# Attention on one core: q and k groups and closing steps moved to other halves, scores issued in pairs

## What was changed

- The q and k groups of sequences 0 to 8 ("alone") go to halves 1, 3, 7, 11 on PE, 1, 4, 8, 12 on ACT, 1, 5, 9, 13 on DVE, all through bank `ma`; v is made in half 4 on PE.
- Scores of these sequences are issued two rounds at a time, in even halves: rounds half - 2 and half - 1, the four matmuls alternating between the two rounds. Round r is thus issued one or two halves earlier than before; DVE and ACT keep their halves.
- For "relaxed" sequences (alone, and not the last of their group: 0, 1, 2, 4, 5, 6, 8) the closing steps lie apart: ACT `attn_oT` 7, PE `attn_proj` 8, DVE `attn_add` 9, ACT `rstd` 10, DVE `prep_norm` 11, PE `prep_xnT` 12 and ACT 13, PE `prep_logits` 14, DVE `prep_top` 15.
- The steps of v have semaphores of their own.

```diff
-        GROUP_HALVES = range(1, 1 + HG)
-        V_HALF = 5
+        QK_HALVES = {"pe": (1, 3, 7, 11), "act": (1, 4, 8, 12), "dve": (1, 5, 9, 13)}
...
+        def alone(b):
+
+            return b < SCAN_FIRST
+
+        def qk_groups(b, half, engine):
+
+            return [g for g in range(HG) if half == (QK_HALVES[engine][g] if alone(b) else 1 + g)]
+
+        def relaxed(b):
+
+            return alone(b) and not last_of_group(1, b)
+
+        def rounds_scored(b, half):
+
+            if alone(b):
+                return [r for r in (half - 2, half - 1) if half % 2 == 0 and r in rounds]
+            return [r for r in (round_of(half),) if r in rounds]
...
-        def qk_bank(g):
-
-            return (ma, mp)[g % 2]
+        def qk_bank(b, g):
+
+            return ma if alone(b) else (ma, mp)[g % 2]
...
-                    if half == 6 and at is not None:
+                    if at is not None and half == (7 if relaxed(at) else 6):
                         attn_oT(at)
...
-                    if half == 8 and at is not None:
+                    if at is not None and half == (10 if relaxed(at) else 8):
                         rstd(prep_act[1], prep_dve[1], at, p_mv, p_lv, p_rs)
...
-                    if half == 7 and at is not None:
+                    if at is not None and half == (9 if relaxed(at) else 7):
                         attn_add(at)
                         prep_stats(1, at)
...
                 elif n - 1 in head:
-                    pe.wait_ge(*attn_dve.at("qk2", head[n - 1]))
+                    pe.wait_ge(*attn_dve.at("qk3", head[n - 1]))
...
                 if g == 0:
                     pe.wait_ge(*attn_act.at("xnT", b))
+                elif alone(b):
+                    pe.wait_ge(*attn_dve.at(f"qk{g - 1}", b))
                 elif g == 1:
                     mp_free(n)
...
-            def attn_v(b):
-                pe.wait_ge(*attn_dve.at(f"qk{HG - 1}", b))
+            def attn_v(n, b):
+                if alone(b):
+                    mp_free(n)
+                else:
+                    pe.wait_ge(*attn_dve.at(f"qk{HG - 1}", b))
                 token_products(mp, a_xnT, wv_s, attn_pe, "v")
...
+            def attn_scores(b, rs):
+
+                for r in rs:
+                    if r % HG == 0:
+                        pe.wait_ge(*attn_dve.at(f"qk{r // HG}", b))
+                    if user_before(b, r):
+                        before, last = user_before(b, r)
+                        pe.wait_ge(*attn_act.at(f"exp{last}", before))
                 for c in range(T):
-                    last = pe.matmul(sc[round_bank(b, r)][:, c * L:(c + 1) * L], qk[rows, g, 0, c * P:(c + 1) * P], qk[rows, g, 1, :],
-                                     start=True, stop=True)
-                last.then_inc(*attn_pe.done(f"score{r}"))
+                    for r in rs:
+                        g, j = r // HG, r % HG
+                        rows = slice(32 * j, 32 * j + 3 * DH)
+                        last = pe.matmul(sc[round_bank(b, r)][:, c * L:(c + 1) * L], qk[rows, g, 0, c * P:(c + 1) * P], qk[rows, g, 1, :],
+                                         start=True, stop=True)
+                        if c == T - 1:
+                            last.then_inc(*attn_pe.done(f"score{r}"))
...
-                    if a is not None and round_of(half) >= 0:
-                        attn_score(n, a, round_of(half))
-                    if at is not None and round_of(half) + HALVES in rounds:
-                        attn_score(n, at, round_of(half) + HALVES)
+                    if a is not None and rounds_scored(a, half):
+                        attn_scores(a, rounds_scored(a, half))
+                    if at is not None and rounds_scored(at, half + HALVES):
+                        attn_scores(at, rounds_scored(at, half + HALVES))
```

More of the change, by code:

```diff
@@ L319, in moe_hybrid_kernel @@
                          Progress(sem("attn_out_act"), ["oT"]))
-        attn_pe = Parts(Progress(sem("attn_qk_pe"), ["xnT"] + [f"qk{g}" for g in range(HG)] + ["v"]),
+        attn_pe = Parts(Progress(sem("attn_qk_pe"), ["xnT"] + [f"qk{g}" for g in range(HG)]),
+                        Progress(sem("attn_v_pe"), ["v"]),
                         Progress(sem("attn_score_pe"), [f"score{r}" for r in rounds]),
@@ L763, in attn_qk @@
                 for n in range(2):
-                    last = act.activation(qk[:, g, n, :], qk_bank(g)[:, n * L:(n + 1) * L], ACT.Identity, bias=bqk_m[:, g, n:n + 1],
+                    last = act.activation(qk[:, g, n, :], qk_bank(b, g)[:, n * L:(n + 1) * L], ACT.Identity, bias=bqk_m[:, g, n:n + 1],
                                           scale=copy_rows[:, LOW_COPY[n]:LOW_COPY[n] + 1])
@@ L862, in phase @@
                         attn_xnT(a)
-                    if half in GROUP_HALVES and a is not None:
-                        attn_qk(a, half - 1)
+                    for g in qk_groups(a, half, "act") if a is not None else []:
+                        attn_qk(a, g)
                     if half == 2 and c is not None:
@@ L887, in phase @@
                         scan_R(c)
-                    if half == 11 and at is not None:
+                    if at is not None and half == (13 if relaxed(at) else 11):
                         prep_xnT(1, at)
@@ L960, in attn_qk @@
                 for n in range(2):
-                    last = dve.scalar_tensor_tensor(out=qk[:, g, n, :], in0=qk_bank(g)[:, n * L:(n + 1) * L],
+                    last = dve.scalar_tensor_tensor(out=qk[:, g, n, :], in0=qk_bank(b, g)[:, n * L:(n + 1) * L],
                                                     scalar=bqk_s[:, g, n:n + 1], in1=qk[:, g, n, :].bitcast(F32), op0=ALU.add,
@@ L1186, in phase @@
                         scan_stats(c)
-                    if half in GROUP_HALVES and a is not None:
-                        attn_qk(a, half - 1)
+                    for g in qk_groups(a, half, "dve") if a is not None else []:
+                        attn_qk(a, g)
                     if half == 3 and c is not None:
                         scan_norm(c)
-                    if half == V_HALF and a is not None:
+                    if half == 5 and a is not None:
                         attn_v(a)
@@ L1201, in phase @@
                         attn_stats(head[n + 1])
-                    if half == 9 and at is not None:
+                    if at is not None and half == (11 if relaxed(at) else 9):
                         prep_norm(1, at)
@@ L1215, in phase @@
                         attn_norm(head[n + 1])
-                    if half == 13 and at is not None:
+                    if at is not None and half == (15 if relaxed(at) else 13):
                         prep_top(1, at)
@@ L1302, in attn_qk @@
                 for w in range(2):
-                    last = pe.matmul(qk_bank(g)[:, w * L:(w + 1) * L], wqk_s[:, g, w, :], a_xnT[:], start=True, stop=True)
+                    last = pe.matmul(qk_bank(b, g)[:, w * L:(w + 1) * L], wqk_s[:, g, w, :], a_xnT[:], start=True, stop=True)
                 last.then_inc(*attn_pe.done(f"qk{g}"))
-            def attn_v(b):
-                pe.wait_ge(*attn_dve.at(f"qk{HG - 1}", b))
-                token_products(mp, a_xnT, wv_s, attn_pe, "v")
[L1310 to L1318, removed]
-                for c in range(T):
-                    last = pe.matmul(sc[round_bank(b, r)][:, c * L:(c + 1) * L], qk[rows, g, 0, c * P:(c + 1) * P], qk[rows, g, 1, :],
-                                     start=True, stop=True)
-                last.then_inc(*attn_pe.done(f"score{r}"))
+            def attn_v(n, b):
[3 more added lines that the diff above has]
+                    pe.wait_ge(*attn_dve.at(f"qk{HG - 1}", b))
+                token_products(mp, a_xnT, wv_s, attn_pe, "v")
+            def attn_scores(b, rs):
[5 more added lines that the diff above has]
+                        pe.wait_ge(*attn_act.at(f"exp{last}", before))
+                for c in range(T):
+                    for r in rs:
[5 more added lines that the diff above has]
+                            last.then_inc(*attn_pe.done(f"score{r}"))
             def attn_oT(n, b):
@@ L1494, in phase @@
                         attn_xnT(n, a)
[L1495 to L1498, removed]
+                    for g in qk_groups(a, half, "pe") if a is not None else []:
+                        attn_qk(n, a, g)
+                    if a is not None and half == (4 if alone(a) else 5):
+                        attn_v(n, a)
                     if half == 5 and c is not None:
@@ L1504, in phase @@
                         scan_xdbl(c)
-                    if half == 7 and at is not None:
+                    if at is not None and half == (8 if relaxed(at) else 7):
                         attn_proj(at)
@@ L1517, in phase @@
                         scan_R(c)
-                    if half == 11 and at is not None:
+                    if at is not None and half == (12 if relaxed(at) else 11):
                         prep_xnT(n, 1, at)
```

(2 more changed lines are left out.)

5 lines of the change are left out of this document (3 added, 2 removed).

## The computation

```python
x_proj = (x @ w_in.T + b_in).reshape(b, l, h, -1)      # h = 16 heads of 8 features
q, k, v = jnp.split(x_proj, 3, axis=-1)
att = jnp.einsum('blhd,bmhd->blmh', q, k) * scale
att = jax.nn.softmax(att, axis=2)
opt = jnp.einsum('blmh,blhd->blhd', att, v).reshape(b, l, d)
return opt @ w_out.T + b_out
```

## Where the time went without the edit

| | |
|---|---|
| median of 3 runs | 1312.56 us (1308.08 to 1318.05) |
| profiled execution | 1314.99 us, its span 1313.3 us |
| granted TensorE clock, mean | 0.834 |
| busy, share of the span | PE 82%, PE weight loads 61%, DVE 65%, ACT 55%, POOL 41% |

### One profiled run, no edit

The page is one execution under the profiler, slowest core; times in us unless marked ns, Lnnn a source line. Parts: engine busy times, 40 slices in busy tenths (PEclk is TensorE's granted clock), DMA queues, the critical chain, the costliest instruction groups (busy, mean ns, idle before and its releaser), DMA issues. The chain is left out here.

```text
span 1313.3 us, 19768 instructions
## 1 busy us (share of the span) xinstructions
PE 1082.6 (82%) x5797; PEld 806.6 (61%) x5797; DVE 852.7 (65%) x2958; ACT 723.2 (55%) x2042; POOL 539.1 (41%) x588
## 2 busy tenths in 40 slices
PE   3778789968998887889896669888899999789883
PEld 2545468845666643466663348666777788577773
DVE  3565756676887878688878865565565666557331
ACT  3777667777876765677765334444344454332220
POOL 3200230026254555735347767333362454734142
PEclk9555559965998966589887689999899999889896
DMA  8400036504342200044320045426454474456783
GB/s 258 126 0 1 10 115 207 156 19 125 97 146 81 62 14 12 29 152 137 113 71 14 21 152 158 150 88 191 138 181 157 150 215 154 137 171 187 233 275 104
DMA packets 109723, 157.89 MB, mean 120 GB/s; under 512 B 10064, under 2 KB 79696, under 8 KB 109488
## 3 DMA queue, kind: packets, MB, share of 16 engines
q1 hardware_dynamic: 96736, 136.34, 33.5%
q0 software_dynamic: 8528, 18.19, 4.5%
q10 hardware_dynamic: 4352, 2.10, 0.6%
HBM read 129.52 MB, written 31.26 MB: 122 GB/s over the span
## 5 line engine op out<-in xcount | busy, mean ns | idle before, releaser
L631 POOL TENSOR_TENSOR rings<-Rs_b,Abc 128x512 f32<-128x512 f32 x128 | 163.2, 1277 | 329.9 <-DVE Pw L1029 328.1
L773 ACT ACTIVATE sc_bank<-sc_bank,nmx_b 128x256 f32<-128x256 f32 x512 | 228.1, 448 | 62.4 <-DVE nmx_b L974 61.8
L845 ACT ACTIVATE hid<-h_bank 128x512 f32<-128x512 f32 x191 | 113.0, 598 | 268.0 <-PE h_bank L1465 268.0
L1379 PE MATMUL sc_bank<-Pw,upto 128*128 128x512 f32 x256 | 161.0, 714 | 84.6 <-DVE Pw L1029 84.2
L1465 PE MATMUL h_bank<-xT,wring 128*128 128x128 f32 x1528 | 211.3, 294 | 22.3 <-DVE xT L1157 12.1
L1465 PEld LDWEIGHTS h_bank<-xT,wring 128*128 128x128 f32 x1528 | 193.0, 204 | 37.5 <-DVE xT L1157 21.5
L974 DVE TENSOR_REDUCE nmx_b<-sc_bank 128x2 f32<-128x512 f32 x256 | 172.7, 683 | 58.8 <-PE sc_bank L1320 57.5
L1474 PE MATMUL h_bank<-wring,hid 128*128 128x128 f32 x1528 | 196.8, 283 | 9.1 <-ACT hid L845 8.9
L1474 PEld LDWEIGHTS h_bank<-wring,hid 128*128 128x128 f32 x1528 | 185.5, 197 | 12.5 <-ACT hid L845 10.8
L1166 DVE COPY eos<-h_bank 128x128 f32<-128x128 f32 x191 | 53.6, 288 | 201.0 <-PE h_bank L1474 192.9
L682 POOL DMA_INDIRECT xg<-xnb,pos x128 | 126.8, 990 | 100.1 <-DVE pos L1133 44.2
(11 more groups left out here) (173 smaller groups left out, 1514.6 us busy)
## 6 DMA issues: line engine op xcount, KB each, us to landing
wring<-wcat SPq DMA_DIRECT2D x191, 512.0 KB, 4.4
stage<-xg SPq DMA_DIRECT2D x41, 256.0 KB, 5.7
yg<-eos SPq DMA_DIRECT2D x41, 256.0 KB, 5.5
wcat<-in_w SPq DMA_DIRECT2D x16, 256.0 KB, 5.6
xg<-stage SPq DMA_DIRECT2D x2, 1536.0 KB, 12.9
X<-in_x SPq DMA_DIRECT2D x16, 128.0 KB, 4.8
xg<-xnb,pos POOLq DMA_INDIRECT x128, 2.3
gbuf<-yg,pos POOLq DMA_INDIRECT x128, 4.3
```

The lines of the kernel that those rows point to most:

```text
L631: pool.tensor_tensor(exp_slot(k).rearrange("p (n d) -> p n d", d=D), Rs[:, c].unsqueeze(1).broadcast_to([P, 4, D]), Abc[:, s].rearrange("p ...
L773: last = act.activation(s[:, c * L:(c + 1) * L], s[:, c * L:(c + 1) * L], ACT.Exp, bias=nmx_b[:, b % 2, c, r:r + 1], accum_out=Z_b[:, b % ...
L845: act.activation(hid[:, b % 2], hb[b % 2][:], ACT.Relu).then_inc(*run_act.done(f"h{b}", r))
L1379: last = pe.matmul(sc[2 + k % 2][:], w[:], v, start=(m == 0), stop=(m == len(products) - 1))
```

## A guess before measuring

No engine was full in attention-alone phases, where PE's product and score filled halves 1 to 4; PE bound phases 6 and 7. Gains 9.6 + 5.0 + 1.7 + 1.0 + 0 + 5.6 = 22.9 us gave 1290 against 1312.56, range 1270 to 1305.

## On the chip

The edit saved 1.1% of the run time.

The changed kernel has a median of 1299.16 us (4 runs, 1297.79 to 1307.62) beside 1315.3 us (4 runs, 1308.08 to 1322.23) of the kernel before; the ratio is 0.9889, 95% interval 0.9845 to 0.9933. Against 1312.56 the forecast was 1290, a ratio of 0.983. The sign and the range held; the gain is about two thirds of the forecast, and its parts lie elsewhere. The profiled execution took 1297.79 us (span 1296.0), 17.2 less than the one of before.

What follows compares the result with a forecast made beforehand.

Steps and rivals of the forecast that it cites:

- The walk: Step-by-step schedule of one relaxed phase: 24.8 us, 25.1 with handovers, a gain of 3.2; 9.6 us for phases 1 to 3.
- the two PE items fill the half: Halves 1 to 4, attention-alone phases: PE's q/k product and score fill each half, products starting 2.73 us apart, while ACT idles.
- Part 1: Attention-alone phases: q and k groups at halves 1, 3, 7, 11 and closings spread; 3.2 us gained per relaxed phase.
- Phase 0, +1.0 forecast: Phase 0, no closings: exponentials start earlier but two qk copies move behind them; gain 1.0 us, between 0 and 1.5.
- One mix bank in place of two costs nothing: q/k groups through one bank: no cost, since four halves (two from 1 to 3) lie between groups.
- Phases 4 and 8, 5.0 forecast: Phases closing a group's last sequence at the old halves, each closing waiting inside its half: gain 2.5 us each, 5.0 together.
- Phases 6 and 7, 5.6 forecast: Phases with expert blocks, PE the bound: scores in twos free 3.8 us of PE a phase; gain 2.8 each, 5.6 together.
- The lower bound of 0: Phases 6 and 7: least gain from scores in twos, if freed PE time turns into waits for hid, xT or exponentials.
- Rival C: Phases 6 and 7: score pairs wait for exponentials behind hid activations, holding up PE 32 us; slower, 1327 us; chance 0.07.
- Phase 5, 1.7 forecast: Phase 5 gains 3.2 us, but the scatter chain returns 1.5 as a PE wait opening phase 6; 1.7 stay.
- rival A: Attention-alone phases: the clock rises, products take 1.03 us instead of 2.08; gain about 40 us, 1273 us; chance 0.12.
- Rival B: Groups only trade places with other waits: 2 us in five phases, 12.7 us in all, 1300 us; chance 0.19.

Runs made afterwards that it cites:

- Closings alone: Only the moved closing steps put on the kernel before, with groups in halves 1 to 4 and single scores in half r + 3: 1318.31 us, 1.0009.
- the pairs alone: Only the paired scores put on the kernel before, with groups in halves 1 to 4 and all closings in the old halves: 1302.71 us, 0.9884.
- the run with early single scores: Against the changed kernel, scores issued one at a time in half r + 2, groups and closings as changed: 1301.54 us, 0.9882 to the kernel before.

## Looking back

### Why the prediction was right or wrong

**Phases 1 to 3: the mechanism was put on the wrong part.** The walk was right in most of its steps and a little short in its sum: 9.6 us forecast, 4.6 + 4.2 + 4.0 = 12.8 measured. But the text called PE's two items in halves 1 to 4 the bound ("the two PE items fill the half") and booked the gain under Part 1, the groups. With the groups back in those halves a phase takes 23.9 us. The step that failed is that reading: PE was nearly full for 11 us, but with the scores early and the closings apart that costs nothing; that ACT then has scores in stock to catch up with is my reading of it, not a measured row. The walk itself had the answer, since its scores come from half r + 1 and r + 2; I moved them in the walk and never priced the move. The diff's word is "in twos"; what it did was issue scores one to two halves earlier. In the old placement every maximum stood in the half of its score: DVE waited 2.3 us a phase for them in the kernel before, and 7.1 us once the groups were spread. A reading beside it was wrong too: with halves 1 to 4 taken off a phase has 12 other halves, not 11, so they take (28.3 - 10.9) / 12 = 1.45 us each and not 1.58; the sum doesn't use it.

**The parts are not a sum.** I took groups and closings as separable. Closings alone are worth 0.1 us a phase and with the head start 3.2 (27.1 to 23.9). In the total the whole change is not told apart from the pairs alone: most of what it gains beside them in phases 1 to 3 and 5 it gives back in phases 0, 4 and 8.

**Phase 0, +1.0 forecast, -3.1 measured.** The term that failed is the 1.0: it counted exponentials that start earlier and not what waits behind them. In phase 0 nothing else fills the gap. With group 1 in half 3, its product stands on PE behind the first pair of scores, and that pair waits 2.0 us for DVE's correction of group 0; ACT waits 3.8 us for the product. The timeline of the changed kernel, and in a fence of its own that of the run with old groups for sequence 0:

```profile
21.25 0.79 PE L1346 MATMUL sc_bank<-qk 24*128 24x256 f32 x4 [2.02 <-DVE qk L980]
21.97 2.08 PE L1324 MATMUL mix_bank<-a_xnT,wqk_s 128*128 128x256 f32 x4
...
24.08 1.02 ACT L783 ACTIVATE qk<-mix_bank,bqk_m,copy_rows 128x256 fp32r<-128x256 f32 x2 [3.80 <-PE mix_bank L1324]
```

```profile
21.22 1.02 ACT L788 ACTIVATE qk<-prep_bank,bqk_m,copy_rows 128x256 fp32r<-128x256 f32 x2 [0.22 <-PE prep_bank L1329]
```

In halves 1 and 2 on two banks group 1 is copied 3 us earlier. "One mix bank in place of two costs nothing" is neither shown nor refuted by this: the product waits for the same correction through the one bank and through the pair before it, and the run moved bank and half together. A part of the loss is the clock. In the kernel before the fourth product of phase 0 took 1.13 us; in the changed kernel none took less than 2.07. In the run with the other order inside a pair, with the same placement, the third product came at the 2.4 GHz level and the phase took 24.7 us, 1.0 less:

```profile
28.14 1.13 PE L1324 MATMUL mix_bank<-a_xnT,wqk_s 128*128 128x256 f32 x4
```

**Phases 4 and 8, 5.0 forecast, 0.1 measured.** The direction of the doubt was right (each closing waits inside its half) but 2.5 was too much. DVE waited 2.0 us for the product of o in phase 4 of the changed kernel, as this row of its waits shows, and 0.5 in phase 4 of the kernel before, in the second fence:

```profile
DVE X L1011 <- PE prep_bank L1306: 2.0, 1, 2.0
```

```profile
DVE X L992 <- PE prep_bank L1287: 0.5, 1, 0.5
```

ACT's longest wait for a maximum, 2.5 us, stands in both kernels. With a half more for the addition, the rstd and the normalisation (and the groups of 0, 4 and 8 back in both runs), DVE's wait in phase 4 fell from 1.7 us to 0.5 and the two phases from 30.0 to 28.0 and from 27.2 to 26.5. The later groups cost something as well: with all groups back the phases were 1.6 and 1.9 us shorter, in phase 4 mostly by groups of other sequences than its own. For phase 8 I had also overlooked that its first part ran at a full clock before (0.70 over the phase, PE busy 18.7 us and not the 22.2 that I read for it), so there were no slow products to spread.

**Phases 6 and 7, 5.6 forecast, 2.5 measured.** PE's load fell as forecast: 34 score matmuls in 8.0 us became 36 in 4.5.

```profile
L1346 PE MATMUL sc_bank<-qk 24*128 24x256 f32 x36 | 4.5, 327 | 1.7 <-DVE qk L980 1.7
```

What failed is the share that I let through: 37.1 us of 39.1 looked like a bound, but PE's 3.5 us less gave 1.3, the rest became waits such as the 1.7 us for DVE's qk in this row. The lower bound of 0 was the nearer one, and the run with early single scores, 0.6 us longer over both phases, leaves almost nothing for the pairs as such. Rival C did not come: PE's waits before pairs in phase 7 were released by DVE's corrections, and in phase 6 one of 0.4 us by an exponential, at its opening.

**Phase 5, 1.7 forecast, 4.3 measured**, and phase 6 gained 1.2. The chain of scatters is there (first issue at 144.91, stage load at 166.36, first up product at 172.88, 4.1 us into phase 6 where it was 3.2 before), so 0.9 of the 1.5 came back, but it shows in phase 6 and I had booked it under phase 5. What ended last there was not the rows but the first block's weights: PE waited 0.6 us for their load before the first up product. No run was made on this chain.

**The clock, rival A.** It did rise for short stretches: 1.00 from 52 to 56 us, with PE busy 3.01 of 4 us, where it had stayed at 0.50 with 4.00 of 4 before.

```profile
52.00:56.00 4.00, 3.01 (x18) 2.05 (x18) 3.35 (x10) 3.84 (x16) 0.00 (x0) 1.00 0.00 0
```

But the price of the rival was wrong: the early single run had the same phases of 24.2 us with products at 2.08 us throughout. With ACT busy 85% of the phase a quicker product had little left to give there. With the closings tight it may be otherwise (28.5 us at 0.50 and 26.8 at 0.63, above).

**Rival B** (12.7 us, 1300) came closest in the total, though not by its mechanism: phases 1 to 3 gained more than twice its 2 us, and phases 0, 4 and 8 gave it back.

### What to carry to other kernels

When a change moves an operation and also groups it, price the two apart: here issuing a score a half ahead of its reader, with the closings apart, brought in phases 1 to 3 what looked like the merit of pairing or of spreading other work. In a program with a fixed order on three engines, look for operations whose reader stands in the same step; a step of lead for those is worth more than freeing an engine that is busy but not waited for, and the relief of one such wait may be worth nothing until the others are gone too. A stage that opens without work in stock (phase 0 here) can lose by an order that costs steady phases nothing. And compare each part with the whole in the total, not only in the phases it was made for: here one part alone was not told apart from the whole.

### What the runs showed of the hardware

Two rounds of scores on different 24-row groups take 0.80 us in either order of their four matmuls (one alone took 0.79), and issued round after round, the first matmul of the second round was recorded 0.38 us ahead of the second of the first. And the granted clock is not told by PE's busy share: 4.00 of 4 us at 0.50 in the kernel before, 3.01 of 4 us at 1.00 in the changed one, in the same phase.
